# Attention: normalising x a whole tile sooner, queries in front of the statistics of x1, and matmuls whose result is not read

## The edit

ACT's normalisation of x (`head_norm`) moves from the start of the tile before to the middle of the tile before that one, with POOL's power for it (`head_rstd`) from u = 0 to u = 10, one tile sooner. On ACT the evacuations of the queries stand in front of the statistics of x1 (`tail_stats`), and POOL's power for x1 (`tail_rstd`) moves from u = 20 to u = 23. In front of three waits and behind the last product of `fold`, and once in `experts`, PE gets matmuls whose result is not read.

```diff
-            def heavy(n, it, b, tail, head):
+            def heavy(n, it, b, tail, head, ahead):
...
-                    if head and u == 0:
-                        head_rstd(n + 1)
+                    if ahead and u == 10:
+                        head_rstd(n + 2)
                     if head and u in (18, 19):
                         third_part(n + 1, u - 18)
-                    if tail and u == 20:
+                    if tail and u == 23:
                         tail_rstd(n - 1)
 
             head_rstd(0)
+            head_rstd(1)
...
             def during(n, b, tail, head, ahead):
 
                 if head:
-                    head_norm(n + 1)
+                    turned(n + 1, 1 - b)
                 if tail:
                     tail_sq(n - 1, 1)
-                if head:
-                    turned(n + 1, 1 - b)
-                if tail:
                     tail_rms(n - 1)
                 if head:
                     values(n + 1, 1 - b)
...
                     second_part(n + 1)
+                if ahead:
+                    head_norm(n + 2)
+                if head:
                     thin(n + 1, 1 - b)
                 forget(n, b, 1)
-                if tail:
-                    tail_stats(n - 1)
                 if head:
                     query(n + 1, 1 - b, 0)
                     query(n + 1, 1 - b, 1)
+                if tail:
+                    tail_stats(n - 1)
                 tail_sq(n, 0)
...
             head_stats(1)
+            head_norm(1)
             values(0, 0)
...
+            def keep_busy(count):
+                for _ in range(count):
+                    nc.tensor.matmul(vb[0][:], ident[:], w_o[:].rearrange("p c n -> p (c n)"), start=True, stop=True)
+
             for g in range(EG):
                 tail_ms(n, g)
+            keep_busy(6)
             for s in range(SUB):
                 tail_wo(n, s)
+            keep_busy(5)
             for c in range(EG):
                 tail_x2t(n, c)
...
+            def keep_busy(count):
+                for _ in range(count):
+                    nc.tensor.matmul(turn[2][:], ident[:], fq[:, 0, 0:512], start=True, stop=True)
+
+            pe.wait_ge(s_dl, NDT)
+            keep_busy(7)
             pe.wait_ge(s_v, 4)
             pe.wait_ge(s_ev, step[0] - BY_ACT)
-            pe.wait_ge(s_dl, NDT)
...
             largest(2)
+            keep_busy(9)
...
             hidden(0, 0, 0, 3)
+            for _ in range(16):
+                nc.tensor.matmul(ps_o[:], ones_c[:], m_c[:, 0:512], start=True, stop=True)
             turn(0, 6)
```

More of the change, by code:

```diff
@@ L406, in body @@
             def body(it, first, last):
-                heavy(it * 2, it, 0, not first, True)
-                heavy(it * 2 + 1, it, 1, True, not last)
+                heavy(it * 2, it, 0, not first, True, not last)
+                heavy(it * 2 + 1, it, 1, True, not last, not last)
             passes(pool, body)
```

## What the kernel has to compute

```python
x = x + attn(_layernorm(x), Wq, Wk, Wv, Wo, Wf1, Wf2, Wg1, Wg2, norm_weight)
x = x + ffn(_layernorm(x), w_q, bn_gamma, bn_beta, keys, down_embed, up_embed)

def attn(x, ...):                     # 16 heads of 16
    q, k, v = silu(x @ Wq), silu(x @ Wk), x @ Wv
    f = sigmoid(x @ Wf1 @ Wf2)
    def step(S, qkvf):                # along the sequence
        S = ft[..., :, None] * S + kt[..., :, None] * vt[..., None, :]
        return S, einsum('bhk,bhkv->bhv', qt, S)
    _, o = scan(step, S0, xs)
    og = o * sigmoid(x @ Wg1 @ Wg2)
    og = og * rsqrt(mean(og * og, per head) + EPS)
    return og * norm_weight @ Wo
```

## The kernel as it stood

| what | before |
|---|---|
| time, median of 3 runs | 3089.32 us (3088.74 to 3089.78) |
| the profiled execution: time, span | 3081.25 us, 3079.4 us |
| a tile of attention, 699.7 to 764.4 us, length | 64.7 us |
| busy in this tile: PE, DVE, ACT, POOL | 46.94, 59.01, 35.46, 58.52 us |
| granted PE clock in this tile | 0.79 |
| DVE's waits for `vb` in this tile | 5.5 us, 6 waits |
| DVE's waits for `vb`, 200 to 1100 us | 73.5 us, 81 waits |
| PE's waits for `xn` / `q_s` / `og` (L860) / `x2` (L869), 200 to 1100 us | 62.2 / 71.6 / 48.3 / 25.0 us |
| span of attention's end and fold, 1080 to 1199 us | 119 us |
| granted PE clock, 1180 to 1210 us; 1300 us on | 0.53; 1.00 |
| first similarity product of `experts`: 6 matmuls L1702 at 1201.30 us; at 1208.91 us | 2.77 us; 1.46 us |
| PE idle ahead of `tail_wo` / `tail_x2t` of the last tile, ahead of L1179 in `fold` | 4.96 / 9.95 / 6.62 us |

### One profiled run, no edit

How to read it: one execution, slowest core, us unless ns; L and a number is a source line. 1 busy time by engine, 2 the same in 40 slices (tenths; PEclk the granted TensorE clock), 3 DMA queues, 4 the chain that set the end, 5 groups by cost and what they waited for, 6 DMA issues and landing times.

```text
span 3079.4 us, 104433 instructions
## 1 busy us (share of the span) xinstructions
PE 2648.7 (86%) x39235; PEld 1948.9 (63%) x39235; DVE 2733.0 (89%) x8176; ACT 1882.7 (61%) x3575; POOL 1893.4 (61%) x2194
## 2 busy tenths in 40 slices
PE   4677767777776564799999999999999999999999
PEld 1222332232232243688888888888888888888888
DVE  4989999899998956899999999999999999999996
ACT  5455555555545233667767767767776776676774
POOL 3999888999889901454555555455555555555554
PEclk8788888787787786899999999999999999999999
DMA  4233333333233230000000000000000000000000
GB/s 143 92 106 110 99 96 95 106 111 102 92 100 95 80 104 13 13 23 23 16 24 23 18 22 23 18 22 23 18 21 23 23 17 23 23 18 22 23 15 16
DMA packets 118569, 156.76 MB, mean 51 GB/s; under 512 B 15168, under 2 KB 82784, under 8 KB 117696
## 3 DMA queue, kind: packets, MB, share of 16 engines
q1 hardware_dynamic: 118208, 151.11, 15.5%
HBM read 104.94 MB, written 33.55 MB: 45 GB/s over the span
## 4 chain that ended last, share of the span: by engine, by line
PE 57%; DVE 2%; issue 1%; POOL 0%; DVEq 0%; ACT 0%; POOLq 0%
PE ps_h L1723 7%; PE ps_a L1737 7%; PE ps_o L1748 7%; PE ps_o L1749 7%; PE ps_o L1750 7%; PE ps_h L1725 7%; PE ps_h L1724 7%; PE ps_s L1702 5%; PE ps_s L1699 1%; DVE i L1804 0%; DVE stage L1875 0%; DVEq L1866 0%; PE ps_s L1711 0%; DVE uh L1862 0%; DVE vl L1865 0%
## 5 line engine op out<-in xcount | busy, mean ns | idle before, releaser
L1525 POOL TENSOR_TENSOR gp<-stage,gp 128x512 f16<-128x512 f32 x512 | 593.9, 1160 | 872.7 <-DVE uh L1862 507.5
L1723 PE MATMUL ps_h<-ext,down_t 128*128 128x128 f16 x4096 | 717.3, 220 | 14.4 <-ACT stage L1615 14.4
L1724 PE MATMUL ps_h<-ext,down_t 128*128 128x128 f16 x4096 | 715.9, 220 | 0.0
L1725 PE MATMUL ps_h<-ext,down_t 128*128 128x128 f16 x4096 | 715.8, 220 | 0.0
L391 POOL TENSOR_TENSOR prod<-state,q_s 128x512 f32<-128x512 f32 x512 | 642.1, 1268 | 91.5 <-DVE state L727 89.6
L1615 ACT ACTIVATE stage<-ps_h,scl 128x512 f32<-128x512 f32 x512 | 350.4, 685 | 468.3 <-PE ps_h L1725 461.8
L1748 PE MATMUL ps_o<-up_s,gp 128*128 128x256 f16 x2048 | 558.5, 273 | 5.2 <-POOL gp L1525 3.2
L1750 PE MATMUL ps_o<-up_s,gp 128*128 128x256 f16 x2048 | 558.6, 273 | 0.0
L1749 PE MATMUL ps_o<-up_s,gp 128*128 128x256 f16 x2048 | 558.5, 273 | 0.0
L1723 PEld LDWEIGHTS ps_h<-ext,down_t 128*128 128x128 f16 x4096 | 401.8, 98 | 49.3 <-ACT stage L1615 14.5
L1875 DVE SCALAR_TENSOR_TENSOR stage<-ps_a,scl,stage 128x512 f32<-128x512 f32 x512 | 381.2, 745 | 45.9 <-PE ps_a L1737 45.8
(11 more groups left out here) (230 smaller groups left out, 5359.3 us busy)
## 6 DMA issues: line engine op xcount, KB each, us to landing
v_d<-v_dram SPq DMA_DIRECT2D x192, 256.0 KB
v_s<-v_p SPq DMA_DIRECT2D x192, 64.0 KB, 2.0
x_in<-in_L_attn_x SPq DMA_DIRECT2D x16, 512.0 KB, 4.0
v_dram<-v_f SPq DMA_DIRECT2D x16, 512.0 KB, 3.1
x_res<-in_L_attn_x SPq DMA_DIRECT2D x16, 512.0 KB, 5.9
x2t_dram<-x2t SPq DMA_DIRECT2D x16, 512.0 KB, 3.0
x_dram<-x SPq DMA_DIRECT2D x16, 512.0 KB, 4.2
exs<-x2t_dram SPq DMA_DIRECT2D x64, 128.0 KB, 2.0
```

Of the source, the lines that this page charges most:

```text
L1525: nc.gpsimd.tensor_tensor(gp[i][:, 1, :, ts], gh[i][:, j], gp[i][:, 0, :, ts], ALU.subtract).then_inc(s_gl, 1)
L1723: nc.tensor.matmul(out_k, down_t[:, 0, c, l, :], xt[i][:, 0, c, :], start=c == 0, stop=False)
L1724: nc.tensor.matmul(out_k, down_t[:, 0, c, l, :], xt[i][:, 1, c, :], start=False, stop=False)
L1725: last = nc.tensor.matmul(out_k, down_t[:, 1, c, l, :], xt[i][:, 0, c, :], start=False, stop=c == EG - 1)
```

## Timing with the edit

Slower: a run takes 2.7% more time than it did.

The change makes the kernel slower: 3174.18 us (median of 4 runs, 3173.1 to 3174.92) against 3089.46 us, ratio 1.0274, 95% interval 1.0256 to 1.0292. The profiled execution has a span of 3171.3 us, 91.9 us more than before; the one profiled before took 3081.25 us, 8 us less than that kernel's median.

What follows compares the result with a forecast made beforehand. The prediction took DVE and POOL to bound each other in attention. It summed 3089 us, plus 43 for 15 longer tiles, minus 5 for the unread matmuls, to 3127 us, range 3095 to 3142.

Steps and rivals of the forecast that it cites:

- The power comes 4.9 us later: Attention tile: POOL's power for x1, behind three products and a kv_p, ends at 744.6 instead of 739.7 us; unit 27 follows.
- Two of DVE's waits: Attention tile: waits of 1.50 and 1.33 us, PE standing behind the queries, go but are swallowed by unit 27's 4.0 us delay.
- The third wait: Attention tile: 1.16 us, PE standing behind the normalised x; its removal is kept, so a tile grows by 2.9 us.
- 15 tiles: Attention: number of tiles with a tail holding x1's power, each growing by 2.9 us, together +43 us.
- The unread matmuls give 5 us: Attention's end, fold and first similarity products: the matmuls raise PE's clock there, counted as -5 us.

## Afterwards

### Why the prediction was wrong

The direction was right, and the size was half: +38 us forecast, +85 us measured, outside the range of 3095 to 3142 us. Ahead of the expert loop the miss was larger: the profiled execution lost 106.7 us there, where +38 us were forecast, and a loop that came out 14.8 us shorter hid some of it.

The main cause is the move of POOL's power for x1 (x behind attention and residual; the power gives the 1 / std of its layer norm) from unit 20 to unit 23 of a tile. In the kernel before, this move alone cost 89 us (3178.2 against 3089.3 us); in the changed kernel, taking it back alone brought 3174.2 us to 3076.6 us.

- **The power comes 4.9 us later and unit 27 with it, by 4.0 us.** Right in mechanism and near in size: counted from POOL's product of unit 18 the power begins 4.9 us later (13.3 against 8.35 us), and the kv of unit 27 (DVE's product of v and k) 4.95 us later on the mean of eleven tiles, after a wait of 6.23 us in the tile looked at.
- **Two of DVE's waits for PE's spread of v that the change aimed at, 1.50 and 1.33 us, are swallowed ahead of unit 27.** Right. Even with the power back at unit 20 a tile took 64.8 us, as before the change. The kernel before had hidden the next limit behind PE's lateness: without it the scan of unit 23 waits 1.37 us for POOL's own product, and unit 27 waits 1.35 us for x1, which hangs on POOL.
- **The third wait, 1.16 us at unit 6, is kept, so a tile grows by 4.0 - 1.16 = 2.9 us.** This is the step that failed. A tile grew by 6.9 us. The sum took everything behind unit 27 to run as before, only shifted. On the mean of eleven tiles the stretch from unit 27 to the second unit of the next tile needed 2.45 us more instead, and of the 1.16 us the rest of the tile kept 0.49. x1 is needed in more than one place: when PE's transposes were moved behind the spreads of units 27 and 28, the wait of unit 27 vanished, three others of 4.36, 1.22 and 2.44 us came, and the tile stayed at 71.6 us. And PE worked slower behind the pause of 8.84 us in which it waited for x1: the granted clock was 0.50 for the next 4.9 us, and the 45 instructions that follow the pause took 15.5 us at 0.62 in all, where the kernel before took 12.1 us at 0.86. With the pause filled by unread matmuls the clock was 1.00 for 5.6 us behind it and the same instructions took 13.5 us in one tile, the shortest of four that recur; the kernel took 1.0215 times as long as the kernel before, against 1.0274 without the filling.
- **15 tiles.** Right. 14 distances between such tiles grew by 95 us together.
- **No term for the start.** This was left out, and 7.9 us were lost there. ACT now normalises the second tile of x before it evacuates the first tile's values, which begins at 33.25 instead of 28.98 us, and the first scan begins at 54.97 instead of 49.19 us; by the scan of the first tile's unit 5 2.8 us of these 5.8 are left. Then POOL's power for x, moved to unit 10, waits 4.30 us in this tile for ACT's variance, and DVE's scan of unit 15 waits 3.87 us for POOL's `kv_p`.
- **The unread matmuls give 5 us.** Right in sign, too small: without them the changed kernel took 19 us more (3193.2 against 3174.2 us). They were expected to pay where they stand, by the clock. In the profiled executions all but 1.3 us of it came in the expert loop behind them, which took 1771.5 us with them and 1792.3 without, at a clock of 1.00 both times; PE has no pauses there with them (400.00 of 400 us busy) and some without (394.35 of 400).

The Trainium skill, in TensorE: Matmul & The Clock Gate, Part 1, says that the throttled clock is the default and that activity releases it. The trace agrees for the pause: the clock was 0.50 in the 4.9 us behind 8.84 us without work, and 1.00 in the 5.6 us behind the same pause filled.

What stays open is how the 2.45 us behind unit 27 divide. Filling the pause gave back 0.60 of them on the mean of eleven tiles. It did not take away the second slow stretch (6.7 us at a clock of 0.50 in the changed kernel, 3.3 us in the kernel before); what that costs, and what ACT's work costs that stands behind x1 in its program (the second half of the keys, the gates), was not tried by itself.

### What to carry to other kernels

Before an instruction is moved down in a busy engine's program, add up what will stand in front of it there and follow its result to every reader; a 1 us instruction that nobody seems to need yet can hold the longest chain of the loop. When waits of the bounding engine are taken away, look for the limit that the next engine sets just behind them: 4 us of waits bought nothing here even with the power back at unit 20, as POOL's chain ended within some tenths of a microsecond of them. A delay that makes TensorE pause is to be priced with the lower clock behind the pause, and not only as a shift.

### What the runs showed of the hardware

- The clock of PE can fall while PE is at work. In the run with the filled pause PE paused no longer than 0.22 us between 740.93 and 750.13 us; yet four matmuls of 16 rows by 512 columns (L844) took 1.98 us at 744.04 and four more 3.57 us at 746.56 us, and the granted clock of the windows went from 1.00 to 0.57. In the changed kernel it fell likewise, from 1.00 (749.9 to 753.2 us) to 0.50 (753.3 to 760.0 us), with PE busy all the time. The same page of the Trainium skill, Part 1, ties the level to how busy PE has been lately. By the busy time of these traces the fall would not be expected, and the measurement decides.
- The expert loop has two speeds at the same clock of 1.00, 1771 to 1773 us and 1786 to 1792 us, and keeps the one it begins with: each of its first seven eighths took 226.8 us in the changed kernel and 228.9 to 230.1 us without the unread matmuls.
- A power of 128x4 elements takes POOL 1.00 us, nearly as long as its product of 128x512 (1.27 us).
